# One more expert taken half by half, and the first half's rounding given to VectorE alone

**Profiler page.** One profiled execution on the slowest core, in us unless ns is written; L12 is line 12 of the kernel. 1 busy time (PEld: TensorE's weight loads), 2 busy tenths in 40 slices (PEclk: granted clock), 3 DMA queues, 4 the chain that ended last, 5 costly groups with the idle time before them and its releaser, 6 DMA issues.

```text
span 113.9 us, 1441 instructions
## 1 busy us (share of the span) xinstructions
PE 100.3 (88%) x445; PEld 77.5 (68%) x445; DVE 87.2 (77%) x131; ACT 84.0 (74%) x117; POOL 67.3 (59%) x86
## 2 busy tenths in 40 slices
PE   5899999799999999999999999999999996792030
PEld 2457877588888878888888888888788774581020
DVE  1489999894674649799999866666669578999962
ACT  4369699966979797888888888888884899444430
POOL 7739349999999999999974988300000007706200
PEclk9999999999999999999999999999999999999855
DMA  3559303305999266416700000000000000000202
GB/s 100 141 156 264 109 0 73 105 18 165 234 343 354 70 151 215 95 50 251 302 1 0 0 0 0 0 0 6 0 0 0 0 0 0 0 0 0 92 0 92
DMA packets 8470, 9.64 MB, mean 85 GB/s; under 512 B 1632, under 2 KB 7048, under 8 KB 8464
## 3 DMA queue, kind: packets, MB, share of 16 engines
q1 hardware_dynamic: 8336, 9.56, 27.0%
q0 software_dynamic: 128, 0.00, 0.1%
HBM read 9.01 MB, written 0.56 MB: 84 GB/s over the span
## 4 chain that ended last, share of the span: by engine, by line
PE 55%; DVE 25%; ACT 8%; issue 5%; SPq 2%; DMA 2%; DVEq 0%; ACTq 0%
PE z L760 9%; PE z L759 9%; PE z L758 9%; PE z L744 4%; PE z L743 4%; PE z L747 4%; ACT h L419 3%; PE y L790 3%; PE y L792 2%; PE y L791 2%; DMA rms_col<-in_L_cond_rms_w_dram 2%; DVE mixed_sum L538 2%; DVE h_lo L515 2%; PE misc L790 2%; PE misc L792 2%
## 5 line engine op out<-in xcount | busy, mean ns | idle before, releaser
L329 POOL TENSOR_TENSOR w_lo<-w_raw,w_hi 128x256 fp32r<-128x256 f32 (+1 forms) x23 | 29.1, 1267 | 6.8 <-ACT w_hi L402 5.3
L515 DVE TENSOR_TENSOR h_lo<-h,h_hi 128x1024 fp32r<-128x1024 f32 x15 | 20.7, 1377 | 9.5 <-ACT h_hi L425 9.5
L509 DVE TENSOR_TENSOR h_lo<-h,h_hi 128x1024 fp32r<-128x1024 f32 x16 | 21.3, 1330 | 7.9 <-ACT h_hi L412 7.9
L419 ACT ACTIVATE h<-z,bias_cols 128x512 f32<-128x512 f32 x30 | 20.0, 679 | 6.8 <-PE z L760 6.1
L409 ACT ACTIVATE h<-z,bias_cols 128x512 f32<-128x512 f32 x32 | 20.8, 686 | 4.1 <-PE z L747 4.1
L758 PE MATMUL z<-h_hi,w_hi 128*128 128x512 f32 x56 | 22.3, 398 | 1.0 <-DVE h_lo L509 1.0
L760 PE MATMUL z<-h_lo,w_hi 128*128 128x512 f32 x56 | 22.3, 398 | 0.0
L759 PE MATMUL z<-h_hi,w_lo 128*128 128x512 f32 x56 | 22.2, 396 | 0.0
L339 POOL CAST w_hi<-w_raw 128x256 fp32r<-128x256 f32 (+1 forms) x19 | 18.4, 971 | 2.0 <-PE misc L792 2.0
L412 ACT ACTIVATE h_hi<-h 128x1024 fp32r<-128x1024 f32 x16 | 17.0, 1062 | 0.5
L425 ACT ACTIVATE h_hi<-h 128x1024 fp32r<-128x1024 f32 x15 | 15.9, 1061 | 0.4
(11 more groups left out here) (152 smaller groups left out, 160.1 us busy)
## 6 DMA issues: line engine op xcount, KB each, us to landing
cw_bc<-cw_rows SPq DMA_DIRECT2D x8, 512.0 KB, 5.3
w_raw<-in_L_cond_W_dram SPq DMA_DIRECT2D x16, 128.0 KB, 3.2
w_raw<-in_L_cond_W_dram SPq DMA_DIRECT2D x8, 256.0 KB, 3.1
x_tok<-in_x_dram SPq DMA_DIRECT2D x2, 256.0 KB, 3.1
out_dram<-x_tok SPq DMA_DIRECT2D x1, 256.0 KB, 2.0
out_dram<-x_tok SPq DMA_DIRECT2D x2, 128.0 KB, 1.7
bias_rows<-in_L_cond_b_dram SPq DMA_DIRECT2D x2, 8.0 KB
k_raw<-in_L_ffn_kernel_dram SPq DMA_DIRECT2D x1, 32.0 KB, 3.7
```

The lines of the kernel that those rows point to most:

```text
L329: pool.tensor_tensor(w_lo[l][:, e % SLOTS, :, :], w_raw[l][:, e % 2, :, :], w_hi[l][:, e % SLOTS, :, :].bitcast(F32), ALU.subtract).then_i ...
L419: act.activation(h2[:, slot, m, :], z2[m][:, :], ACT.Relu, bias=bias_col(2, e, m)).then_inc(h2_ready, 1)
L509: dve.tensor_tensor(h1_lo[:, slot, :, :], h1[:, slot, :, :], h1_hi[:, slot, :, :].bitcast(F32), ALU.subtract).then_inc(h1_lo_ready, 1)
L515: dve.tensor_tensor(h2_lo[:, slot, :, :], h2[:, slot, :, :], h2_hi[:, slot, :, :].bitcast(F32), ALU.subtract).then_inc(h2_lo_ready, 1)
```

**Starting point.**

| what | value |
|---|---|
| time, median of 2 runs | 115.85 us (115.8 to 115.91) |
| the profiled execution, its own time | 115.67 us |
| span of its profile | 113.9 us |
| TensorE matmul busy | 100.3 us (88%) |
| VectorE busy | 87.2 us (77%) |
| ScalarE busy | 84.0 us (74%) |
| GpSimd busy | 67.3 us (59%) |
| VectorE add of the expert sum (L538), 12 times | 11.8 us, 991 ns each |
| VectorE low part of layer 2 (L515), 15 times | 20.7 us, 1377 ns each |
| chain that ended last | PE 55%, DVE 25%, ACT 8%, issue 5% |

**Task.**

```python
h1 = relu(einsum('bsh,ehm->bsem', x, W1) + b1)      # H=128, M=256, E=8
h2 = relu(einsum('bsem,emn->bsen', h1, W2) + b2)
out_e = einsum('bsen,enh->bseh', h2, W3) + b3
cond = einsum('bseh,bse->bsh', out_e, cw).astype(bfloat16)
x_q = (cond.astype(float32) / s_in).astype(float8_e4m3fn)
k_q = (kernel.astype(float32) / s_k).astype(float8_e4m3fn)
y = (dot(x_q, k_q) * (s_in * s_k)).astype(bfloat16) + bias
return x + y
```

**Patch.** Five experts in place of four are taken half by half, so that half 0 is complete after unit 10 of 0 to 15, and the split weights get five slots (`SLOTS = LATE`). The two last rounding steps of half 0 and its output additions move from GpSimd to VectorE, in portions between the units. The last matmul of half 0 moves ahead of layer 2 of the last unit, and ScalarE scales its result before the last unit's ReLUs. VectorE adds half 0 to the input only after the last rounding of half 1, so the store of half 0 is issued then.

```diff
-    LATE = E // 2
+    LATE = E // 2 + 1
...
-            pool.wait_ge(qr_ready, 1)
-            pool.tensor_tensor(q_s[:, 0, :], q_v[:, 0, :], q_r[:, 0, :], ALU.add).then_inc(qs_ready, 1)
-            pool.wait_ge(qs_ready, 1)
-            pool.tensor_tensor(cond_q[:, 0, :], q_s[:, 0, :], q_r[:, 0, :], ALU.subtract).then_inc(cond_q_ready, 1)
...
-            link(pool.tensor_tensor(y_part, y_part, bias, ALU.add))
-            pool.tensor_tensor(x_part, x_part, y_part, ALU.add).then_inc(y_out_ready[0], 1)
...
             for s in range(2, U - 1):
                 relu1(s + 1)
-                if s == FIRST_END + 2:
-                    act.wait_ge(scales_ready, 2)
-                    act.wait_ge(cond_ready, 1)
-                    act.activation(q_a[:, 0, :], cond_out[:, 0, :], ACT.Copy, scale=inv_lo[:, 0:1]).then_inc(qa_ready, 1)
-                if s == FIRST_END + 3:
-                    nan_marks(*PIECES[0])
-                relu2(s)
+                relu2(s, {FIRST_END + 2: first_quotient, FIRST_END + 3: first_marks}.get(s))
                 high2(s)
+            scaled_result(*PIECES[0])
...
-            scaled_result(*PIECES[0])
             for h, c0, c1, n in PIECES[1:]:
...
                     mix(FIRST_END)
                     add(FIRST_END, cond_out[:, 0, :], cond_ready)
+                if s == FIRST_END + 3:
+
+                    dve.wait_ge(qr_ready, 1)
+                    dve.tensor_tensor(q_s[:, 0, :], q_v[:, 0, :], q_r[:, 0, :], ALU.add).then_inc(qs_ready, 1)
+                    dve.wait_ge(qs_ready, 1)
+                    dve.tensor_tensor(cond_q[:, 0, :], q_s[:, 0, :], q_r[:, 0, :], ALU.subtract).then_inc(cond_q_ready, 1)
                 h1_low(s + 1)
-                units = MIXES.get(s, [s - 2])
-                if s != FIRST_END + 2:
-                    for r in units:
-                        mix(r)
-                h2_low(s)
-                if s != FIRST_END + 2:
-                    for r in units:
-                        add(r)
+                units = MIXES.get(s, [s - 2] if s != FIRST_END + 2 else [])
+                for r in units:
+                    mix(r)
...
                     rounder(q_m[:, 0, :], q_r[:, 0, :]).then_inc(qr_ready, 1)
+                h2_low(s)
+                for r in units:
+                    add(r)
...
             add(U - 2)
+            first_y, first_x, bias = out_parts(*PIECES[0][:3])
+            dve.wait_ge(ffn_bias_loaded, 16)
+            dve.wait_ge(y_bf_ready[0], 1)
+            dve.tensor_tensor(first_y, first_y, bias, ALU.add).then_inc(first_biased, 1)
             last_low(1)
             last_low(2)
...
-            dve.wait_ge(ffn_bias_loaded, 16)
+            dve.wait_ge(first_biased, 1)
+            dve.tensor_tensor(first_x, first_x, first_y, ALU.add).then_inc(y_out_ready[0], 1)
             for h, c0, c1, n in PIECES[1:]:
...
+            pe.wait_ge(k_q_ready, 1)
+            pe.wait_ge(warm_ready, 2)
+            pe.wait_ge(h1_ready, U * MT)
+            last_layer(*PIECES[0])
+
 
             s = U - 1
             layer2(s, (0,))
             layer3(s - 1)
             layer2(s, (1,))
-
-            pe.wait_ge(k_q_ready, 1)
-            pe.wait_ge(warm_ready, 2)
-            pe.wait_ge(h1_ready, U * MT)
-            last_layer(*PIECES[0])
```

More of the change, by code:

```diff
@@ L242, in adaln_ffn @@
         y_out_ready = [sem("y_out_ready0"), sem("y_out_ready1")]
+        first_biased = sem("first_biased")
         stored = sem("stored")
@@ L384, in _ @@
             pool.tensor_tensor(k_v[:, :], k_v[:, :], k_a[:, :], ALU.add).then_inc(k_v_ready, 1)
-            pool.wait_ge(qr_ready, 1)
-            pool.tensor_tensor(q_s[:, 0, :], q_v[:, 0, :], q_r[:, 0, :], ALU.add).then_inc(qs_ready, 1)
-            pool.wait_ge(qs_ready, 1)
-            pool.tensor_tensor(cond_q[:, 0, :], q_s[:, 0, :], q_r[:, 0, :], ALU.subtract).then_inc(cond_q_ready, 1)
-            pool.wait_ge(ffn_bias_loaded, 16)
-            pool.wait_ge(y_bf_ready[0], 1)
-            y_part, x_part, bias = out_parts(*PIECES[0][:3])
-            link(pool.tensor_tensor(y_part, y_part, bias, ALU.add))
-            pool.tensor_tensor(x_part, x_part, y_part, ALU.add).then_inc(y_out_ready[0], 1)
         @block.scalar
@@ L412, in relu1, with relu2 @@
                 act.activation(h1_hi[:, slot, :, :], h1[:, slot, :, :], ACT.Copy).then_inc(h1_hi_ready, 1)
-            def relu2(s):
+            def relu2(s, between=None):
                 e, slot = UNITS[s][0], s % 2
@@ L419, in relu2 @@
                     act.activation(h2[:, slot, m, :], z2[m][:, :], ACT.Relu, bias=bias_col(2, e, m)).then_inc(h2_ready, 1)
+                    if m == 0 and between is not None:
+                        between()
             def high2(s):
@@ L454, in scaled_result, with first_quotient, first_marks @@
                     .then_inc(y_bf_ready[h], 1)
+            def first_quotient():
+                act.wait_ge(scales_ready, 2)
+                act.wait_ge(cond_ready, 1)
+                act.activation(q_a[:, 0, :], cond_out[:, 0, :], ACT.Copy, scale=inv_lo[:, 0:1]).then_inc(qa_ready, 1)
+            def first_marks():
+                nan_marks(*PIECES[0])
             for s in range(2, U - 1):
                 relu1(s + 1)
-                if s == FIRST_END + 2:
-                    act.wait_ge(scales_ready, 2)
-                    act.wait_ge(cond_ready, 1)
-                    act.activation(q_a[:, 0, :], cond_out[:, 0, :], ACT.Copy, scale=inv_lo[:, 0:1]).then_inc(qa_ready, 1)
-                if s == FIRST_END + 3:
-                    nan_marks(*PIECES[0])
-                relu2(s)
+                relu2(s, {FIRST_END + 2: first_quotient, FIRST_END + 3: first_marks}.get(s))
                 high2(s)
+            scaled_result(*PIECES[0])
             s = U - 1
```

**After the run.** Faster: a run takes 2.7% less time than it did.

The changed kernel takes 112.81 us (median of 11 runs), the kernel before 115.86 us in the same comparison. The ratio is 0.9734, 95% interval 0.9723 to 0.9745: 3.05 us faster, 2.7%, by more than the forecast 2.05 us.

A forecast was written before the change was run, and what follows sets the result against it. TensorE was taken to set the pace until half 0 is rounded. Savings of 1.7 us for waits, 0.4 for a slowed add and 0.3 in the tail, less 0.3 for a store, gave -2.1 us: 113.8 us, range 112.9 to 115.1.

The forecast's parts named there:

- TensorE sets the pace until half 0 is rounded: Steady step: TensorE is busy for all 5.60 us, VectorE 3.71 and ScalarE 4.71, so TensorE sets the pace.
- ScalarE's 2.07 us of idle time for the sum of half 0: Where half 0 is rounded, ScalarE idles 2.07 us for the sum of half 0 and falls behind.
- TensorE then waits for two low parts: TensorE waits 1.0 us for layer 1's low part of the last unit, 0.7 for layer 2's of the unit before.
- VectorE and ScalarE would have room: ScalarE has about 0.9 us free per step, VectorE 1.9; both run up to a microsecond late, then catch up.
- What it put at nothing: Half 0's matmuls only change places, and the earlier need of experts 4 to 7 costs nothing.
- the change brings half 0 forward by one unit: Half 0 comes one unit earlier; both engines, late in two steps, should catch up before the last unit.
- the two waits: TensorE's waits for two low parts around the last unit are both taken away, 1.7 us saved.
- a slowed addition: VectorE's add of 1.78 us beside GpSimd's rounding, mean 0.99: some 0.4 us saved that the waits don't hold.
- 0.3 in the tail: Tail, where a VectorE add takes 0.86 us beside GpSimd's output additions: 0.3 us saved.
- 0.3 for a store: Half 0's store, issued with the last two, may cost 0.3 us.
- The rival: VectorE's portions delay low parts in units 12 and 13, TensorE waits, three stores crowd the end: 117.0 us; slower 0.04.

**Why the prediction fell short.**

The main cause of the measured 3.05 us (115.86 to 112.81) is the new order of the same instructions on VectorE and ScalarE (the rounding of the fp8 matrix and of half 0 ahead of VectorE's low part of layer 2 and its add, ScalarE's quotient and marks between its two ReLUs), together with an empty GpSimd in the tail. Put into the kernel before alone, the order made it 1.6 us faster (ratio 0.986): it took 2.39 us from the stretch before half 1 is finished and lost 0.72 us again in the tail behind it. What separates that kernel from the changed one lies in the tail, 8.53 us against 7.19, where GpSimd's output additions of half 0 hold up VectorE's sums of half 1. Putting two GpSimd additions back into the changed kernel's tail, with a result that nobody reads, cost 1.25 us.

The new order with only GpSimd's output additions taken away was not run; that little else counts in the tail rests on those 1.25 us against the 1.34 between the two tails.

**The direction and the waits that it named were right.** The prediction saw that TensorE sets the pace until half 0 is rounded, that ScalarE's 2.07 us of idle time for the sum of half 0 makes it late, and that TensorE then waits for two low parts. In the changed kernel that idle time is 0.48 us and both waits are gone. It was also right that VectorE and ScalarE would have room: they are busy 5.46 and 4.72 us, then 5.40 and 5.40 us in two steps of about 5.6 us, and TensorE loses nothing. What it put at nothing was nothing: TensorE's matmuls take 100.4 us against 100.3, and with the weights of one more expert needed early the low part of layer 1 in step 11 begins at 75.50 us against 75.47.

**What it credited was partly wrong.** It began from "the change brings half 0 forward by one unit", which would let the lateness die out. Alone, the earlier unit does that in part: with five experts and nothing else changed the kernel was 1.0 us faster, and of the two waits 0.7 us stayed. But in the changed kernel, going back to four experts gave the same ratio (0.9740 against 0.9734). The order prevents the lateness that the earlier unit would have given time for, so the two gains don't add up. The move of the last two rounding steps off GpSimd brought nothing either: with them put back on GpSimd the time was 112.79 us.

**The step that failed is the sizing of three terms, all to the same side.** The forecast added up 1.7 us for the two waits, 0.4 for a slowed addition and 0.3 in the tail, less 0.3 for a store: -2.1 us. The traces show -3.0. TensorE's matmuls on either side of the two waits, before the change, and then those at the second place after it:

```profile
94.30 0.40 PE L792 MATMUL y<-h_lo,w_hi 128*128 128x512 f32 x1
95.69 0.50 PE L758 MATMUL z<-h_hi,w_hi 128*128 128x512 f32 x1 [0.99 <-DVE h_lo L509]
...
96.96 0.40 PE L760 MATMUL z<-h_lo,w_hi 128*128 128x512 f32 x1
98.08 0.47 PE L790 MATMUL misc<-h_hi,w_hi 128*128 128x512 f32 x1 [0.72 <-DVE h_lo L515]
```

```profile
96.16 0.40 PE L765 MATMUL z<-h_lo,w_hi 128*128 128x512 f32 x1
96.46 0.47 PE L795 MATMUL misc<-h_hi,w_hi 128*128 128x512 f32 x1
```

- The two waits were put at 1.7 us, the times that the view of waits gives. That view counts from the modelled end of a matmul of 0.40 us, but in a full pipeline of this kernel matmuls start 0.23 us apart. By start times the gaps were 95.69 - 94.30 = 1.39 and 98.08 - 96.96 = 1.12 us, so 2.05 us over the cadence were lost. After the change the first gap is gone (a matmul that starts at 94.24 us is followed by half 0's at 94.48) and the second is 96.46 - 96.16 = 0.30, so 1.98 us came back: 0.3 us more than priced. The other 0.4 us of the stretch came out at the size forecast for the slowed addition, which took 1.78 us and takes 0.69. That the 0.4 us is all its doing is argued and not shown: VectorE worked without a pause from it to the last low part, for which TensorE waited 0.8 us before and 0.5 after.
- The tail was put at 0.3 us from the one sum of half 1 that took 0.86 us; it takes 0.42 now, so this alone is 0.44. The other, of 0.54 us, was held up too and takes 0.42 as well. With what follows them the tail gave 0.62 us.
- The store of half 0, issued with the last two, was priced at 0.3 us. It cost nothing: the span ends 2.18 us after the last addition before the change and 2.17 us after it.

Together these are 0.9 us of the 1.0 between 113.8 and 112.81, and the reason that the time lies just under the range of 112.9 to 115.1.

**The rival** was that VectorE's added portions hold back the low parts, TensorE waits, and the stores crowd the end. The portions did fill VectorE's steps nearly to the end, but no wait came of it, and the stores did not crowd.

**How GpSimd holds VectorE up.** The traces show it where a VectorE instruction with two operands in SBUF begins while a GpSimd addition runs: 1.78 in place of 0.69 us for an add, 1.12 and 0.97 in place of 0.42 for the sums, 2.08 in place of 1.23 for a low part. An instruction that reads one of its tensors from PSUM keeps its time beside it (0.47 us, against 0.48 with GpSimd idle). The Trainium skill, page "SBUF — State Buffer", section "Who interferes with whom", says that a VectorE instruction with two SBUF inputs and a GpSimd instruction that reads SBUF share an interface, and that the one that comes second waits for the first to end. The traces agree in the numbers above, and in GpSimd's own: its additions, 1.2 us when they come first, take 2.2 us when they start beside a low part.

**What to carry to other kernels.**

Where engines work their queues in order, look first at what the late engine waits for and what could stand ahead of that wait: here the same instructions in another order took 2.4 us off the stretch that sets the pace, and a structural change with the same aim, worth 1.0 us by itself, added nothing to it. Before work goes to GpSimd to relieve VectorE, see which VectorE instructions will stand beside it; an addition that VectorE does in 0.69 us can hold it up for 1.1. And when a stretch gets shorter, look at what the next one now runs beside: here 0.7 of 2.4 us were lost again until that work was moved as well.

**What the runs showed of the hardware that had not been expected.**

GpSimd's hold on VectorE looks like turns and not like slowing: the one that begins first keeps its time. In the changed kernel with the rounding steps back on GpSimd, a low part that begins 0.16 us before a GpSimd addition keeps its 1.22 us, and that addition takes 2.21; with VectorE's new order alone, the GpSimd addition that begins 0.29 us before a low part takes 1.29, and the low part 2.08. In the tail of the kernel with two GpSimd additions put in, the loss of 1.25 us is the lengthening of the two sums, and the VectorE instructions between and behind them keep their times to 0.02 us. The same two rounding steps on GpSimd cost 0.1 us where they began behind a low part of VectorE, and stretched two low parts by 0.85 and 0.83 us where they began before them. GpSimd's spans are rough, so the sizes rest on VectorE's.
